# Attention with GpSimd's two sums split by the masked terms, and the previous layer's tail moved two units earlier

## The chip, the cores and the metric

One core of one Trainium2 chip runs the whole kernel. The metric is the device time in microseconds (us). Before the change three runs took 3908.57, 3914.38 and 3919.68 us; the median is 3914.38 us.

Engines are named as in the profile: PE (TensorE) with PEld (its weight loads), DVE (VectorE), ACT (ScalarE), POOL (GpSimd), SP (SyncE, which issues most DMAs).

## The reference

An adaptive layer norm is followed by six transformer layers on four sequences of 1024 tokens (D = 128, 16 heads of 8, hidden size 512), then by a second norm and a small mixture of experts. Nearly all time goes to the six layers:

```
smask[i, j] = (i & j) == 0                        # 1024 x 1024
def layer(h):
    q, k, v = h @ wq + bq, h @ wk + bk, h @ wv + bv        # 16 heads of 8
    scores = einsum(q, k) * scale * smask
    a = softmax(scores)                                    # masked scores are 0, not -inf
    h = ln(h + (a @ v) @ wo + bo, g1, be1)
    return ln(h + gelu(h @ w1 + b1) @ w2 + b2, g2, be2)
```

A masked score counts as exp(0 - max). So the denominator is a sum over allowed keys plus a count times exp(-max), and the output gets "masked terms": exp(-max) times the sum of the values of all masked keys.

## The kernel before, in words

Layer and sequence give 6 x 4 = 24 iterations of one loop, run one after the other. In each, the allowed pairs of the mask are packed into 24 **units** u0 to u23 of up to 128 x 1024 scores: eight for each of three sets (upper queries with lower keys, lower with lower, lower with upper). Each engine has its own instruction list, written out by hand, and waits on semaphores.

**Score phase.** For u0 to u23, PE multiplies a unit into one of two PSUM buffers (`ring`, L591; units alternate between them, so u+2 waits until u is copied), ACT copies it scaled into `score` (L837), and DVE folds it into running maxima in the PSUM tile `red` (L1042; the first unit of each of the first two sets is copied, L1039). Between the units stands the **tail** of the iteration before: its denominators, output projection, first layer norm, and feed-forward. Tables (`PE_SLOT`, `DVE_SLOT`, `ACT_SLOT`, `DEN_AFTER` and the like) say after which unit each engine does which step. The steps, in order: `den_by_token` (L553, L555: PE sums POOL's and DVE's partial sums by head), reciprocals (DVE L1110 to L1114), `spread` (PE L540), the normalising product (DVE L1120), project0 (PE L498), add_att (DVE L977), mean0, centre0 (DVE L919), square0, var0, log0 and rstd0 (ACT L742, L748), norm0, affine0 (ACT L754), up00 and up01 (PE L515) with gelu00 and gelu01 (ACT L801), down0 (PE L521), add_ffn0 (DVE L983), and the same again for the second half of the tokens (up10, gelu10, up11, gelu11, down1, add_ffn1).

**The middle.** DVE masks the row maxima (L1010), PE turns them to tokens and back (`rows_by_token` L572, `spread_rows` L563), with DVE's maximum by key block between (L1017, L1019), and DVE makes the shift operand (L1025), once for each half of the queries.

**Softmax phase.** For u0 to u23, DVE adds the shift (L1063), ACT takes the exponential (L849), PE multiplies by the values (L629). POOL sums the exponentials of u0 to u15 (L1271 for the first unit of a set, L1274); DVE those of u16 to u23, after its last shift (L1093, L1096). PE also spreads exp(-max) over lanes (L637), ACT copies that out (L861), and POOL multiplies it with the sums of masked values (L1260). The second layer norm of the tail and the three projections of the next iteration (PE L532, ACT L815, L819, L823) stand between units. SP reloads keys and values in the layout of the scores (16 DMAs each); the next iteration's first score unit waits for the keys.

Two points in time are used below. **D** is where the denominators by token are ready (start of L1110). **S** is the start of the first shift operand of an iteration (first L1025). Iteration 7 has S = 1121.10 us; the D before it is 1059.09 us, the D after it 1201.59 us.

Of the kernel before, what the change touches and what calls it, by code (L numbers as in the profile page):

```python
# [16 lines left out]
ALU = mybir.AluOpType  # L17
# [86 lines left out]
SET_UNITS = len(PACKED)  # L104
# [8 lines left out]
def adaln_kernel(nc, x_t, pe_t, wa, wb, lnf, c_t, wmod, w_gate, we1, we3, we2,  # L113
                 ident_c, sel_c, mean_c, neg_c, cnt_c, floor_c, ind_c,
                 h_dram, v_dram, out):
    with ExitStack() as ctx:
# [209 lines left out]
        def queries_of(ap, run):  # L326

            return view(ap, run[5], run[6])
# [7 lines left out]
                                for u in range(SUNITS)] for part in (POOLP, DVEP))  # L336


        DEN_AFTER, SPREAD_AFTER = 3, 5
        REC_AFTER, NORM_ATT_AFTER = 3, 5  # L340
        PE_SLOT = {7: ["project0"], 9: ["mean0"], 11: ["var0"], 15: ["up00"], 17: ["up01"], 20: ["down0"]}
        DVE_SLOT = {7: ["add_att"], 9: ["centre0"], 11: ["norm0"], 21: ["add_ffn0"]}
        ACT_SLOT = {9: ["square0"], 11: ["log0", "rstd0"], 13: ["affine0"], 16: ["gelu00"], 18: ["gelu01"]}
        PE_LATE = ("up10", "up11", "down1")
        ACT_LATE = ("gelu10", "gelu11")


        E8_AFTER, E0_AFTER, ETOK_AFTER = 1, 3, 4
        LOW_MAX_AFTER, ADD_FFN_AFTER, LOW_SHIFT_AFTER = 1, 3, 4
        MEAN_AFTER, CENTRE_AFTER, SQUARE_AFTER, VAR_AFTER = 4, 8, 7, 7  # L350
        RSTD_AFTER, NORM_AFTER, AFFINE_AFTER = 10, 13, 14
# [103 lines left out]
        def _(pe):  # L455
# [120 lines left out]
            def iteration(it, with_tail=True, with_next=True):  # L576


                pe.wait_ge(s_qev, it + 1)
                pe.wait_ge(s_kx, it * 256 + 256)  # L580
                for u in range(SUNITS):
                    if u >= 2:
                        pe.wait_ge(s_free, ONE + it * SUNITS + u - 1)
                    elif u == 1 and with_tail:
                        pe.wait_ge(s_dend, it * (len(DVEP) + 1))
                    pe.sem_inc(s_past, 1)
                    for g, low, col in UNITS[u]:
                        j, q, dims = SETS[g][0] * LOWS + low, SETS[g][1], query_dims(low)
                        for r in range(4):
                            rows, to = slice(32 * r, 32 * r + 32), slice(r % 2 * 64, r % 2 * 64 + 64)  # L590
                            last = mm(flat_like(ring[to, u % 2, :], r // 2 * HALF + col, dims), kd[rows, :, j],  # L591
                                      view(qry[rows, :], q * HALF, dims), start=True, stop=True)
                    last.then_inc(s_full, 1)
                    if with_tail:
                        if u == DEN_AFTER:
                            den_by_token(it - 1)
                        if u == SPREAD_AFTER:
                            spread(it - 1)
                        for step in PE_SLOT.get(u, ()):
# [10 lines left out]
                pe.wait_ge(s_mev, it * 2 + 2)  # L610
                rows_by_token(red, 0, s_rtr)
                if with_tail:
                    tail(it - 1, PE_LATE[1])
                pe.wait_ge(s_m, it * M_STEPS + 4)
                spread_rows(ring[:, 0, :], 0, s_mb)
                if with_tail:
                    tail(it - 1, PE_LATE[2])

                pe.wait_ge(s_vx, it * 256 + 256)
                for u in range(SUNITS):  # L620
                    if with_tail and u == SET_UNITS:
                        pe.wait_ge(s_lin, it * ITER_LN)
                    pe.wait_ge(s_exp, it * SUNITS + u + 1)
                    pe.sem_inc(s_past, 1)
                    for g, low, col in UNITS[u]:
                        j, q, dims = SETS[g][0] * LOWS + low, SETS[g][1], query_dims(low)
                        for t in range(4):
                            rows, to = slice(t % 2 * 64, t % 2 * 64 + 64), slice(32 * t, 32 * t + 32)
                            last = mm(view(acc[to, :], q * HALF, dims), vd[rows, t // 2, :, j],  # L629
                                      flat_like(score[rows, :], u * UNIT + t // 2 * HALF + col, dims),  # L630
                                      start=(j == 0), stop=((g, low) == LAST[q]), skip_group_check=True)
                    if u == SUNITS - 1:
                        last.then_inc(s_pv, 1)
                    if u == E8_AFTER:
                        pe.wait_ge(s_e8, it + 1)
                        for cols in TILE_COLS:
                            last = nc.tensor.transpose(red[:, cols], e8[:, cols], ident[:])  # L637
                        last.then_inc(s_e8t, 1)
                    if with_tail and u == MEAN_AFTER:
                        pe.wait_ge(s_e0, it + 1)  # L640
                        tail(it - 1, "mean2")
                    if with_tail and u == VAR_AFTER:
                        tail(it - 1, "var2")
                    if with_next and u == V_AFTER:
                        if with_tail:
                            pe.wait_ge(s_lnorm, it * ITER_LN + PRE_LN)
                        else:
                            pe.wait_ge(s_e0, it + 1)
                        project(it + 1, "v", red)
                    if with_next and u == K_AFTER:  # L650
                        pe.wait_ge(s_vev, ONE + it + 2)
                        project(it + 1, "k", red)
                    if with_next and u == Q_AFTER:
                        pe.wait_ge(s_kev, it + 2)
                        project(it + 1, "q", red)

            project(0, "v", ring[:, 0, :])
            project(0, "k", ring[:, 1, :])
# [10 lines left out]
            for step in PE_LATE + ("mean2", "var2"):  # L669
                tail(ITERS - 1, step)  # L670


# [57 lines left out]
        def _(act):  # L730
# [80 lines left out]
            def evacuate(n, name, src=red[:]):  # L811
# [17 lines left out]
            def iteration(it, with_tail=True, with_next=True):  # L829
# [10 lines left out]
                        for step in ACT_SLOT.get(u, ()):  # L840
                            tail(it - 1, step)

                if with_tail:
                    for step in ACT_LATE:
                        tail(it - 1, step)
# [41 lines left out]
            for step in ACT_LATE + ("square2", "log2", "rstd2", "affine2"):  # L887
                tail(ITERS - 1, step)

            base = PRE_LN + ITERS * ITER_LN  # L890
# [22 lines left out]
        def _(dve):  # L913
# [83 lines left out]
            def iteration(it, with_tail=True, with_next=True):  # L997
# [32 lines left out]
                for k, run in enumerate(MAXP):  # L1030
# [5 lines left out]
                    if low == 0 and g < 2:  # L1036
                        if g == 1 and not sides[0]:
                            dve.wait_ge(s_mev, it * 2 + 1)
                        V.tensor_copy(r, s).then_inc(s_max, 1)  # L1039
                    else:  # L1040
                        dve.wait_ge(s_max, base + newest[sides])
# [45 lines left out]
                for k, run in enumerate(DVEP):  # L1087
                    u, low, sides = run[:3]
                    if k == 0 or DVEP[k - 1][0] != u:
                        dve.wait_ge(s_exp, it * SUNITS + u + 1)  # L1090
                    s, r = scores_of(run), queries_of(ring[:, 1, :], run)
                    if low == 0:
                        V.tensor_copy(r, s).then_inc(s_dend, 1)  # L1093
# [5 lines left out]
                V.tensor_copy(q_t[:, 0, :], ring[:, 1, :]).then_inc(s_dend, 1)  # L1099

                dve.wait_ge(s_pv, ONE + it + 1)
                dve.wait_ge(s_ec, it + 1)
# [132 lines left out]
        def _(pool):  # L1235
# [6 lines left out]
            with pool.Fori(0, ITERS) as it:  # L1242
# [12 lines left out]
                                vt.rearrange("p (l j) -> p j l", l=LO)[:, ::-1, ::-1], ALU.subtract)\  # L1255
                    .then_inc(s_z, 1)

                pool.wait_ge(s_e0, it + 1)
                pool.wait_ge(s_z, zb + 11)
                P.tensor_tensor(n_t, ct, n_t, ALU.mult).then_inc(s_ec, 1)  # L1260

                base = it * len(POOLP)
                for k, run in enumerate(POOLP):
                    u, low = run[:2]
                    if k == 0 or POOLP[k - 1][0] != u:
                        pool.wait_ge(s_exp, it * SUNITS + u + 1)
                    if k:
# [83 lines left out]
```

## Time and profile before

| What | Value |
|---|---|
| median of three runs | 3914.38 us |
| the profiled execution | 3909.88 us, span 3908.0 us |
| PE, DVE, ACT, POOL busy | 75%, 71%, 49%, 40% of the span |
| PE's mean granted clock | 0.845 of full speed |
| L1042 DVE, maxima | 894.5 us, 4512 instructions |
| L1274 POOL, sums | 1024.3 us, 1776 instructions |

No engine is busy throughout: each waits for the others in turn. So the shares of busy time say little, and the kernel is read as a loop: which instruction releases which, and how long a turn takes. A timeline row gives start, duration, engine, line, operation, tiles, one shape, the number of merged instructions, and in brackets how long the engine had been idle and what ended that.

### The profile page before, as it was taken

Reading aid. Unit: us, or ns where it says so; the run is one execution under the profiler, and the core shown is the slowest. Engines: PE = TensorE matmul, PEld = TensorE weight load, DVE = VectorE, ACT = ScalarE, POOL = GpSimd, SP = SyncE. Lnnn points to the kernel's source line nnn. Section 1 sums busy time; section 2 is a strip of 40 time slices with the busy share of each in tenths; the row PEclk is TensorE's granted clock in tenths of the full one; section 3 lists DMA queues with packets and bytes.
Section 4 is the critical chain, followed back from the end, with each engine's and each line's share of the span. In section 5 each row is a group of like instructions: output and inputs, shape, how many; then the busy total and the mean of one; then the engine's idle time right before and its main releaser. Section 6 shows DMA issues by size and latency. Waiting matters only on the chain.

```text
span 3908.0 us, 111375 instructions
## 1 busy us (share of the span) xinstructions
PE 2946.0 (75%) x41404; PEld 2024.8 (52%) x41404; DVE 2755.7 (71%) x9831; ACT 1931.0 (49%) x2185; POOL 1544.6 (40%) x2118
## 2 busy tenths in 40 slices
PE   5677777777777877777778778777777777766599
PEld 3455555555555555555555555555555555543233
DVE  4877786786786786786786777777678678663544
ACT  4354564464563564554554555555446446446122
POOL 2524624623633632642642552552462462340000
PEclk8788888888888888888888888888888888877799
DMA  3101101100100110110110110110110110020000
GB/s 98 25 3 41 42 14 30 42 24 20 42 27 17 42 30 13 43 34 10 43 42 2 42 42 2 42 42 7 37 42 20 24 42 25 12 76 11 3 8 11
DMA packets 88207, 114.89 MB, mean 29 GB/s; under 512 B 62065, under 2 KB 65521, under 8 KB 87713
## 3 DMA queue, kind: packets, MB, share of 16 engines
q1 hardware_dynamic: 84256, 95.59, 9.2%
q10 hardware_dynamic: 3456, 12.58, 0.8%
q8 instruction: 326, 5.34, 0.6%
q14 instruction: 169, 1.38, 0.1%
HBM read 66.18 MB, written 29.36 MB: 24 GB/s over the span
## 4 chain that ended last, share of the span: by engine, by line
PE 35%; POOL 25%; issue 15%; DVE 13%; ACT 9%; POOLq 2%; DMA 1%; DVEq 0%; SPq 0%; ACTq 0%
POOL big L1274 23%; PE ring L591 9%; PE acc L521 5%; PE acc L553 4%; ACT score L837 4%; DVE red L1042 4%; PE acc L515 4%; PE ring L563 2%; PE acc L555 2%; PE acc L724 2%; DVE big L1019 2%; PE ring L713 1%; DVE big L1017 1%; PE ring L714 1%; POOL big L1271 1%
## 5 line engine op out<-in xcount | busy, mean ns | idle before, releaser
L1042 DVE TENSOR_TENSOR red<-red,score 128x128 f32<-128x128 f32 (+5 forms) x4512 | 894.5, 277 | 296.5 <-ACT score L837 288.1
L1274 POOL TENSOR_TENSOR big<-big,score 128x128 f32<-128x128 f32 (+4 forms) x1776 | 1024.3, 577 | 139.2
L837 ACT ACTIVATE score<-ring 128x1024 f32<-128x1024 f32 x576 | 553.8, 982 | 1016.2 <-PE ring L591 1012.3
L591 PE MATMUL ring<-big 32*64 32x64 f32 (+5 forms) x18432 | 789.1, 326 | 190.1 <-ACT score L837 89.4
L591 PEld LDWEIGHTS ring<-big 32*64 32x64 f32 x18432 | 665.9, 196 | 416.6 <-issue 409.4
L1063 DVE TENSOR_TENSOR score<-ring,score 128x128 f32<-128x128 f32 (+5 forms) x2736 | 773.2, 380 | 0.8
L1260 POOL TENSOR_TENSOR big<-big 128x1024 f32<-128x1024 f32 x24 | 58.3, 2428 | 1727.9 <-ACT big L861 1727.9
L629 PE MATMUL acc<-score,big 64*32 64x64 f32 (+5 forms) x18432 | 627.3, 287 | 134.2 <-ACT score L849 133.3
L629 PEld LDWEIGHTS acc<-score,big 64*32 64x32 f32 x18432 | 519.1, 154 | 329.5 <-issue 304.5
L849 ACT ACTIVATE score<-score 128x1024 f32<-128x1024 f32 x576 | 560.8, 1031 | 57.9 <-DVE score L1063 51.5
L1250 POOL TENSOR_TENSOR big<-big 128x512 f32<-128x512 f32 x240 | 304.4, 1269 | 71.7 <-DMA v_scratch<-big 49.7
L553 PE MATMUL acc<-sel,big 128*128 128x8 f32 x768 | 196.2, 362 | 180.1 <-POOL big L1274 180.1
L515 PE MATMUL acc<-att,wb_s 128*128 128x512 f32 x384 | 243.2, 766 | 83.6 <-ACT big L801 65.8
L553 PEld LDWEIGHTS acc<-sel,big 128*128 128x128 f32 x768 | 188.6, 332 | 183.4 <-POOL big L1274 183.4
L1096 DVE TENSOR_TENSOR ring<-ring,score 128x64 f32<-128x64 f32 (+4 forms) x1488 | 277.1, 272 | 3.5 <-DVE ring L1096 3.5
L801 ACT ACTIVATE big<-acc,wb_s 128x512 f32<-128x512 f32 x192 | 126.7, 686 | 279.5 <-PE acc L515 279.0
L1110 DVE TENSOR_TENSOR big<-acc,big 128x128 f32<-128x128 f32 x24 | 7.0, 292 | 337.8 <-PE acc L553 337.8
L563 PE MATMUL ring<-ident,big 128*128 128x128 f32 x384 | 82.8, 387 | 190.6 <-DVE big L1019 190.6
L563 PEld LDWEIGHTS ring<-ident,big 128*128 128x128 f32 x384 | 66.3, 202 | 228.8 <-issue 147.4
L521 PE MATMUL acc<-big,wb_s 128*128 128x512 f32 x384 | 183.3, 621 | 1.6 <-ACT big L801 1.6
L515 PEld LDWEIGHTS acc<-att,wb_s 128*128 128x128 f32 x384 | 85.3, 247 | 161.8 <-issue 154.5
L532 PE MATMUL red<-big,wa_s 128*128 128x512 f32 x280 | 154.9, 679 | 0.0
(189 smaller groups left out, 3104.4 us busy)
## 6 DMA issues: line engine op xcount, KB each, us to landing
big<-h_scratch SPq DMA_DIRECT2D x28, 512.0 KB, 3.9
wb_s<-in_wb SPq DMA_DIRECT2D x24, 581.0 KB, 4.9
v_scratch<-big SPq DMA_DIRECT2D x24, 512.0 KB, 3.2
big<-big SPq DMA_DIRECT2D x384, 32.0 KB
big<-v_scratch SPq DMA_DIRECT2D x384, 32.0 KB, 2.0
res<-h_scratch SPq DMA_DIRECT2D x24, 512.0 KB, 3.3
h_scratch<-att ACTq DMA_DIRECT2D x24, 512.0 KB, 4.8
wa_s<-in_wa SPq DMA_DIRECT2D x24, 193.5 KB, 2.5
```

What stands on the lines that cost most here:

```text
L515: mm(acc[:, c * HALF:(c + 1) * HALF], w1[:, 2 * p + c, :], att[:, t * HALF:(t + 1) * HALF], start=True, stop=True).then_inc(s_w1, 1)
L521: last = mm(DOWN_BANKS[t], w2[:, c, :], gl[:, c, :], start=(c == 0), stop=(c == FCH - 1))
L553: last = mm(acc[:, to:to + SIDE_HEADS], den[:, q, cols], sel[:], start=True, stop=q == 1)
L591: last = mm(flat_like(ring[to, u % 2, :], r // 2 * HALF + col, dims), kd[rows, :, j], view(qry[rows, :], q * HALF, dims), start=True, stop ...
L629: last = mm(view(acc[to, :], q * HALF, dims), vd[rows, t // 2, :, j], flat_like(score[rows, :], u * UNIT + t // 2 * HALF + col, dims), sta ...
L837: A(unit_view(score[:, u * UNIT:(u + 1) * UNIT], UNIT_COLS[u]), unit_view(ring[:, u % 2, :], UNIT_COLS[u]), ACT.Copy, scale=SCALE).then_in ...
L849: A(s, s, ACT.Exp).then_inc(s_exp, 1)
L1042: V.tensor_tensor(r, r, s, ALU.max).then_inc(s_max, 1)
L1063: last = V.tensor_tensor(s, queries_of(ring[:, SETS[u // SET_UNITS][1], :], run), s, ALU.add)
L1096: V.tensor_tensor(r, r, s, ALU.add).then_inc(s_dend, 1)
L1250: P.tensor_tensor(v[:, :, 1, :], v[:, :, 1, :], v[:, :, 0, :], ALU.add).then_inc(s_z, 1)
L1274: P.tensor_tensor(r, r, s, ALU.add).then_inc(s_den, 1)
```

## The change

- POOL sums u0 to u7 as soon as their exponentials come, then multiplies the masked terms, then sums u8 to u15. Before, the product stood first.
- The tail's steps stand two units earlier in the score phase (project0 after u5 and not u7, and so on), and both up products and both gelu steps of the second half are now between units. down1 stays in the middle.
- The middle has another order on PE: the second `rows_by_token` comes before the first `spread_rows`, and the second `spread_rows` behind the first unit of the softmax phase.
- DVE's sums of u16 to u23 go to `red` and no longer to `ring[:, 1]`; the next iteration's projections go to `ring[:, 1]` and no longer to `red`.

```diff
-        DEN_AFTER, SPREAD_AFTER = 3, 5
-        REC_AFTER, NORM_ATT_AFTER = 3, 5
-        PE_SLOT = {7: ["project0"], 9: ["mean0"], 11: ["var0"], 15: ["up00"], 17: ["up01"], 20: ["down0"]}
...
-        PE_LATE = ("up10", "up11", "down1")
-        ACT_LATE = ("gelu10", "gelu11")
+        DEN_AFTER, SPREAD_AFTER = 1, 3
+        REC_AFTER, NORM_ATT_AFTER = 1, 3
+        PE_SLOT = {5: ["project0"], 7: ["mean0"], 9: ["var0"], 13: ["up00"], 15: ["up01"], 17: ["down0"], 19: ["up10"],
+                   21: ["up11"]}
+        DVE_SLOT = {5: ["add_att"], 7: ["centre0"], 9: ["norm0"], 17: ["add_ffn0"]}
...
-        E8_AFTER, E0_AFTER, ETOK_AFTER = 1, 3, 4
+        LOW_SPREAD_AFTER, E8_AFTER, E0_AFTER, ETOK_AFTER = 0, 2, 4, 5
@@ PE, score phase @@
-                    elif u == 1 and with_tail:
-                        pe.wait_ge(s_dend, it * (len(DVEP) + 1))
@@ PE, middle @@
-                if with_tail:
-                    tail(it - 1, PE_LATE[0])
                 pe.wait_ge(s_free, ONE + it * SUNITS + SUNITS)
+                pe.wait_ge(s_mev, it * 2 + 2)
+                rows_by_token(red, 0, s_rtr)
                 pe.wait_ge(s_m, it * M_STEPS + 2)
                 spread_rows(ring[:, 1, :], 1, s_mb)
...
                 if with_tail:
-                    tail(it - 1, PE_LATE[2])
+                    tail(it - 1, "down1")
@@ PE, softmax phase @@
+                    if u == LOW_SPREAD_AFTER:
+                        pe.wait_ge(s_m, it * M_STEPS + 4)
+                        spread_rows(ring[:, 0, :], 0, s_mb)
...
-                        project(it + 1, "v", red)
+                        pe.wait_ge(s_b, it * 2 + 2)
+                        project(it + 1, "v", ring[:, 1, :])
@@ DVE, sums of the upper units @@
-                    s, r = scores_of(run), queries_of(ring[:, 1, :], run)
+                    s, r = scores_of(run), queries_of(red[:], run)
@@ POOL @@
-                pool.wait_ge(s_e0, it + 1)
-                pool.wait_ge(s_z, zb + 11)
-                P.tensor_tensor(n_t, ct, n_t, ALU.mult).then_inc(s_ec, 1)
...
                     u, low = run[:2]
+                    if u == SET_UNITS and POOLP[k - 1][0] != u:
+                        pool.wait_ge(s_e0, it + 1)
+                        pool.wait_ge(s_z, zb + 11)
+                        P.tensor_tensor(n_t, ct, n_t, ALU.mult).then_inc(s_ec, 1)
```

POOL's list in the loop, before, from the last step on the values (L1253) on; L1260 is the masked product, L1271 and L1274 are the sums of u0 and u1:

```order
L1253 TENSOR_TENSOR big<-big 128x1024
L1258 REGISTER_ALU
L1259 REGISTER_ALU
L1260 TENSOR_TENSOR big<-big 128x1024
L1266 ISA
L1271 TENSOR_TENSOR big<-score,one 128x1024
```

The same place after the change (two lines of the file fewer, so L1253 is now L1251 and L1271 is L1269):

```order
L1251 TENSOR_TENSOR big<-big 128x1024
L1264 ISA
L1269 TENSOR_TENSOR big<-score,one 128x1024
L1264 REGISTER_ALU
L1266 ISA
```

The product has left the head of the list; it stands 37 sums further on, as L1262 ahead of u8.

ACT's list before, from affine0 (L754) to the first exponential's table load; L837 are the copies of units, L801 the gelu steps, and a `2x304` copy is u15 or u23:

```order
L754 ACTIVATE att<-big,wb_s 128x512 x2
L837 ACTIVATE score<-ring 128x1024
L837 ACTIVATE score<-ring 128x2x304
L837 ACTIVATE score<-ring 128x1024
L801 ACT_TABLE_LOAD
L801 ACTIVATE big<-acc,wb_s 128x512 x2
L837 ACTIVATE score<-ring 128x1024 x2
L801 ACTIVATE big<-acc,wb_s 128x512 x2
L837 ACTIVATE score<-ring 128x1024 x4
L837 ACTIVATE score<-ring 128x2x304
L801 ACTIVATE big<-acc,wb_s 128x512 x4
L849 ACT_TABLE_LOAD
```

After (L750, L833, L797 and L842 are the same lines):

```order
L750 ACTIVATE att<-big,wb_s 128x512 x2
L833 ACTIVATE score<-ring 128x1024 x3
L797 ACT_TABLE_LOAD
L797 ACTIVATE big<-acc,wb_s 128x512 x2
L833 ACTIVATE score<-ring 128x2x304
L833 ACTIVATE score<-ring 128x1024
L797 ACTIVATE big<-acc,wb_s 128x512 x2
L833 ACTIVATE score<-ring 128x1024 x4
L797 ACTIVATE big<-acc,wb_s 128x512 x2
L833 ACTIVATE score<-ring 128x1024 x2
L797 ACTIVATE big<-acc,wb_s 128x512 x2
L833 ACTIVATE score<-ring 128x2x304
```

The last four gelu instructions stood behind u23's copy; now two stand behind u20 and two behind u22, ahead of u23's copy, and the table load of the exponential follows that copy.

PE's list before, from the end of u23 to the first products with the values (L629); L515 are up10 and up11, L521 is down1:

```order
L572 MATMUL ring<-ident,big 128x128 x8
L515 MATMUL acc<-att,wb_s 128x512 x2
L563 MATMUL ring<-ident,big 128x128 x8
L572 MATMUL red<-ident,big 128x128 x8
L515 MATMUL acc<-att,wb_s 128x512 x2
L563 MATMUL ring<-ident,big 128x128 x8
L521 MATMUL acc<-big,wb_s 128x512 x4
L629 MATMUL acc<-score,big 32x512 x4
```

After (L629 is L621):

```order
L572 MATMUL ring<-ident,big 128x128 x8
L572 MATMUL red<-ident,big 128x128 x8
L563 MATMUL ring<-ident,big 128x128 x8
L521 MATMUL acc<-big,wb_s 128x512 x4
L621 MATMUL acc<-score,big 32x512 x4
L563 MATMUL ring<-ident,big 128x128 x8
```

Both up products have left the middle, and the second transposition of maxima (L563) now follows the first product with the values.

## Rows read from the trace of the kernel before

**Rows 1.** The page, chain that ended last, by line
```profile
POOL big L1274 23%; PE ring L591 9%; PE acc L521 5%; PE acc L553 4%; ACT score L837 4%; DVE red L1042 4%; PE acc L515 4%; PE ring L563 2%; PE acc L555 2%; PE acc L724 2%; DVE big L1019 2%; PE ring L713 1%; DVE big L1017 1%; PE ring L714 1%; POOL big L1271 1%
```
**Rows 2.** Waits: engine, line, waited for: total us, times, longest
```profile
PE acc L553 <- POOL big L1274: 180.1, 24, 23.2
DVE res L983 <- PE acc L521: 80.9, 25, 13.9
```
**Rows 3.** Timeline of POOL, iteration 7: masked product, and last sums
```profile
1136.26 2.43 POOL L1260 TENSOR_TENSOR big<-big 128x1024 f32<-128x1024 f32 x1 [71.47 <-ACT big L861]
...
1167.04 24.05 POOL L1274 TENSOR_TENSOR big<-big,score 128x512 f32<-128x512 f32 x37
```
**Rows 4.** The line L1260 over the run: count, ns min/median/max, first and last start
```profile
L1260 POOL TENSOR_TENSOR big<-big x24: 2409/2426/2462, 133.5 to 3433.1; 128x1024 f32<-128x1024 f32 x24
```
**Rows 5.** Timeline of PE: first and last rows of den_by_token before D
```profile
1048.65 0.59 PE L553 MATMUL acc<-sel,big 128*128 128x8 f32 x2 [6.64 <-POOL big L1274]
...
1055.50 3.56 PE L553 MATMUL acc<-sel,big 128*128 128x8 f32 x16
```
**Rows 6.** Timeline of ACT after S = 1121.10: table load and first two exponentials
```profile
1125.49 1.28 ACT L849 ACT_TABLE_LOAD   x1
1126.78 2.00 ACT L849 ACTIVATE score<-score 128x1024 f32<-128x1024 f32 x2
```
**Rows 7.** Timeline of ACT in the last tail, a table load behind a wait
```profile
3520.34 1.28 ACT L801 ACT_TABLE_LOAD   x1 [2.21 <-PE acc L515]
```
**Rows 8.** Timeline of DVE from S on: shift operand, u0 and u1, maxima, add_ffn1
```profile
1121.10 1.23 DVE L1025 SCALAR_TENSOR_TENSOR ring<-ring,neg 128x1024 f32<-128x1024 f32 x1 [2.12 <-PE ring L563]
1122.37 2.61 DVE L1063 TENSOR_TENSOR score<-ring,score 128x1024 f32<-128x1024 f32 x6
...
1126.15 1.22 DVE L1019 TENSOR_TENSOR big<-big 128x1024 f32<-128x1024 f32 x1
...
1132.00 0.75 DVE L983 SCALAR_TENSOR_TENSOR res<-acc,wb_s,att 128x512 f32<-128x512 f32 x1 [1.78 <-PE acc L521]
```
**Rows 9.** Timeline of POOL at 913.5 and 916.1 us: the same operation twice
```profile
913.47 1.26 POOL L1250 TENSOR_TENSOR big<-big 128x512 f32<-128x512 f32 x1
...
916.16 1.80 POOL L1250 TENSOR_TENSOR big<-big 128x512 f32<-128x512 f32 x1
```
**Rows 10.** Timeline of DVE at 916.1 us
```profile
916.13 0.69 DVE L1114 COPY big<-big 128x1024 f32<-128x1024 f32 x1
```
**Rows 11.** Timeline of DVE, score phase: u8 begins, centre0, sixteen maxima, last mask
```profile
1072.83 1.28 DVE L1039 COPY red<-score 128x512 f32<-128x512 f32 x2
...
1075.60 1.27 DVE L919 TENSOR_TENSOR res<-res,acc 128x512 f32<-128x512 f32 x2
1078.58 3.34 DVE L1042 TENSOR_TENSOR red<-red,score 128x256 f32<-128x256 f32 x16 [1.70 <-ACT score L837]
...
1115.36 1.22 DVE L1010 TENSOR_TENSOR big<-red,neg 128x1024 f32<-128x1024 f32 x1
```
**Rows 12.** Timeline of ACT in the score phase: log0's table load, affine0
```profile
1079.39 1.28 ACT L742 ACT_TABLE_LOAD   x1
...
1086.01 1.53 ACT L754 ACTIVATE att<-big,wb_s 128x512 f32<-128x512 f32 x2
```
**Rows 13.** Timeline of PE in the score phase: units, up01, down0, up10
```profile
1078.91 2.65 PE L591 MATMUL ring<-big 32*64 32x256 f32 x72
...
1095.68 3.58 PE L515 MATMUL acc<-att,wb_s 128*128 128x512 f32 x4 [2.77 <-ACT big L801]
...
1102.99 3.70 PE L521 MATMUL acc<-big,wb_s 128*128 128x512 f32 x8
...
1112.21 1.96 PE L515 MATMUL acc<-att,wb_s 128*128 128x512 f32 x4 [0.51 <-DVE res L983]
```
**Rows 14.** Timeline of PE: the next iteration's first score units
```profile
1178.31 6.00 PE L591 MATMUL ring<-big 32*64 32x512 f32 x104 [3.29 <-issue]
```
**Rows 15.** Window inside den_by_token: stretch, PE busy, granted clock, DMA share and GB/s
```profile
1049.00:1058.00 9.00, 9.00 (x44) 0.50 0.00 0
```

More of the change, by code:

```diff
@@ L336, in adaln_kernel @@
                                 for u in range(SUNITS)] for part in (POOLP, DVEP))
-        DEN_AFTER, SPREAD_AFTER = 3, 5
-        REC_AFTER, NORM_ATT_AFTER = 3, 5
-        PE_SLOT = {7: ["project0"], 9: ["mean0"], 11: ["var0"], 15: ["up00"], 17: ["up01"], 20: ["down0"]}
-        DVE_SLOT = {7: ["add_att"], 9: ["centre0"], 11: ["norm0"], 21: ["add_ffn0"]}
-        ACT_SLOT = {9: ["square0"], 11: ["log0", "rstd0"], 13: ["affine0"], 16: ["gelu00"], 18: ["gelu01"]}
-        PE_LATE = ("up10", "up11", "down1")
-        ACT_LATE = ("gelu10", "gelu11")
-        E8_AFTER, E0_AFTER, ETOK_AFTER = 1, 3, 4
+        DEN_AFTER, SPREAD_AFTER = 1, 3
[3 more added lines that the diff above has]
+        DVE_SLOT = {5: ["add_att"], 7: ["centre0"], 9: ["norm0"], 17: ["add_ffn0"]}
+        ACT_SLOT = {7: ["square0"], 9: ["log0", "rstd0"], 11: ["affine0"], 14: ["gelu00"], 16: ["gelu01"], 20: ["gelu10"],
+                    22: ["gelu11"]}
+        LOW_SPREAD_AFTER, E8_AFTER, E0_AFTER, ETOK_AFTER = 0, 2, 4, 5
         LOW_MAX_AFTER, ADD_FFN_AFTER, LOW_SHIFT_AFTER = 1, 3, 4
@@ L604, in iteration @@
                 rows_by_token(ring[:, 0, :], 1, s_rtr)
-                if with_tail:
-                    tail(it - 1, PE_LATE[0])
                 pe.wait_ge(s_free, ONE + it * SUNITS + SUNITS)
+                pe.wait_ge(s_mev, it * 2 + 2)
+                rows_by_token(red, 0, s_rtr)
                 pe.wait_ge(s_m, it * M_STEPS + 2)
                 spread_rows(ring[:, 1, :], 1, s_mb)
-                pe.wait_ge(s_mev, it * 2 + 2)
-                rows_by_token(red, 0, s_rtr)
                 if with_tail:
[L613 to L616, printed above, removed]
-                    tail(it - 1, PE_LATE[2])
+                    tail(it - 1, "down1")
                 pe.wait_ge(s_vx, it * 256 + 256)
@@ L648, in iteration @@
                             pe.wait_ge(s_e0, it + 1)
-                        project(it + 1, "v", red)
+                        pe.wait_ge(s_b, it * 2 + 2)
+                        project(it + 1, "v", ring[:, 1, :])
                     if with_next and u == K_AFTER:
                         pe.wait_ge(s_vev, ONE + it + 2)
-                        project(it + 1, "k", red)
+                        project(it + 1, "k", ring[:, 1, :])
                     if with_next and u == Q_AFTER:
                         pe.wait_ge(s_kev, it + 2)
-                        project(it + 1, "q", red)
+                        project(it + 1, "q", ring[:, 1, :])
             project(0, "v", ring[:, 0, :])
@@ L668, in _ @@
                     tail(ITERS - 1, step)
-            for step in PE_LATE + ("mean2", "var2"):
+            for step in ("down1", "mean2", "var2"):
                 tail(ITERS - 1, step)
@@ L809, in tail, with evacuate @@
                             .then_inc(s_hst, 16)
-            def evacuate(n, name, src=red[:]):
+            def evacuate(n, name, src=ring[:, 1, :]):
                 if name == "v":
@@ L841, in iteration @@
                             tail(it - 1, step)
-                if with_tail:
-                    for step in ACT_LATE:
-                        tail(it - 1, step)
                 for u in range(SUNITS):
@@ L886, in _ @@
                     tail(ITERS - 1, step)
-            for step in ACT_LATE + ("square2", "log2", "rstd2", "affine2"):
+            for step in ("square2", "log2", "rstd2", "affine2"):
                 tail(ITERS - 1, step)
@@ L1038, in iteration @@
                             dve.wait_ge(s_mev, it * 2 + 1)
+                        if g == 0 and not sides[0] and with_tail:
+                            dve.wait_ge(s_dend, it * (len(DVEP) + 1))
                         V.tensor_copy(r, s).then_inc(s_max, 1)
@@ L1090, in iteration @@
                         dve.wait_ge(s_exp, it * SUNITS + u + 1)
-                    s, r = scores_of(run), queries_of(ring[:, 1, :], run)
+                    s, r = scores_of(run), queries_of(red[:], run)
                     if low == 0:
+                        if with_tail:
+                            dve.wait_ge(s_lnorm, it * ITER_LN + PRE_LN)
+                        dve.wait_ge(s_e0, it + 1)
                         V.tensor_copy(r, s).then_inc(s_dend, 1)
@@ L1098, in iteration @@
                 dve.wait_ge(s_dend, base + len(DVEP))
-                V.tensor_copy(q_t[:, 0, :], ring[:, 1, :]).then_inc(s_dend, 1)
+                V.tensor_copy(q_t[:, 0, :], red[:]).then_inc(s_dend, 1)
                 dve.wait_ge(s_pv, ONE + it + 1)
```

## The prediction
> **What bounds the kernel now.** I read the chain of waits first. Its largest line is POOL's sum of exponentials, 23% of the span [rows 1], though POOL is busy only 40% of it: one stretch of POOL's work per iteration stands on the path. The list of waits says where it is waited for: den_by_token on PE, 180.1 us over 24 iterations, 7.5 us each [rows 2]. Then the timelines of one iteration. A turn of the loop has two parts, from S to the next D and from D to the next S, and I take each from iteration 7: S = 1121.10 [rows 8], POOL's last sum ends at 1167.04 + 24.05 = 1191.09 = S + 70.0 [rows 3], D follows 10.5 us later at S + 80.5; the D before S was at 1055.50 + 3.56 = 1059.06 [rows 5], so D to S is 62.0. That turn is 142.5 us. Over the run the masked product starts from 133.5 to 3433.1, 23 turns of 143.46 us [rows 4]; the difference is in turns where add_ffn1 waits longer for down1: DVE waits 80.9 us for it in 25 waits [rows 2].
>
> From S to D POOL decides: it sits idle until the masked product can start, at S + 15.2, then works without a gap for 54.8 us [rows 3]. From D to S no engine decides alone: the tail's chain runs through PE, DVE and ACT, and the 20 units left share the same engines.
>
> **S to D after the change.** POOL no longer waits for the masked product's operand but for the first exponential. u0's shift takes about half of the 2.61 us of u0 and u1 [rows 8], so it is done at S + 2.5. In the trace of before gelu11 holds ACT until S + 4.4 and the table load ends the way to u0's exponential at S + 6.7 [rows 6]. With gelu11 gone from the middle ACT is free, but its table load costs the same 1.28 us, and it does not go ahead of the wait: in the last tail ACT stood idle 2.21 us for PE and only then loaded [rows 7]. So u0's exponential ends at 2.5 + 0.1 + 1.28 + 1.05 = S + 4.95. POOL works the same 54.8 us from S + 5.1, and would end at S + 59.9. It is not starved: the units after the first cost it 24.05 / 7 = 3.4 us each [rows 3], and two exponentials take 2.00 us [rows 6].
>
> One cost is new. In the trace POOL's L1250 takes 1.26 us, but 1.80 us where it started 0.03 us after DVE's copy L1114 of 0.69 us [rows 9, 10]: POOL was held for 0.54 us, 78% of DVE's instruction. In the changed order POOL's first sum starts at S + 5.1, just behind DVE's L1019, which starts at 1126.15 = S + 5.05 and takes 1.22 us [rows 8]. Its cost lies between nothing, if only copies do this, and 1.2 us or a little more if it holds for all of it; I take 78% of 1.22, 0.95 us, by the nearest row. The Trainium skill (SBUF — State Buffer, section "Who interferes with whom") says that a VectorE instruction with two SBUF inputs takes a read port that GpSimd's reads need, and that the later one stands fully still; L1019 is of that kind. By the rule the term would be 1.2 us and the sum 6 us higher; of this kind of instruction the trace of before has none beside POOL's sums.
>
> So POOL ends at S + 60.9, and D is 10.5 us behind, at S + 71.4. The other conditions of den_by_token are earlier: add_ffn1 no longer waits 1.78 us [rows 8], because down1 now runs before u0's product and not behind the second transposition; so the next score units start at about 1.8 us less than 1178.31 - 1121.10 = 57.2 [rows 14], at S + 55.4, and the two that stand ahead of den_by_token need some 3.5 us, until S + 58.9. The other new places of transposes and the other banks have their operands earlier than they are wanted and cost nothing; DVE's new waits (own sums, own norm) are met when it arrives. Cover there is 2 us: if u1 came later than S + 60.9 it would set D.
>
> **D to S after the change.** Here the change costs. Twenty-two units and not twenty are left behind D, and up10, up11, gelu10, gelu11 join them. Times from D, before and after:
> - centre0 starts at 16.5 before [rows 11]. DVE has done u4 to u7, the mask, and 2.8 us of u8 and u9 (1072.83 to 1075.60). Now it does u2 and u3 instead, sixteen maxima of 3.34 us, and waits some 0.4 us for u3's copy: 17.5.
> - From centre0 to affine0's end ACT's list is the same in length (two squares, two copies, log and rstd with two table loads, two copies, affine): before it ends at 28.5 [rows 12], now at 29.5. up00, two units of PE, a copy, gelu00 and up01 follow in the same pattern, with a little more waiting for u10's and u11's copies; up01 before ends at 1099.26 = 40.2 [rows 13], now at 41.6.
> - Before, PE had u18 to u20 to do while gelu01 ran and began down0 at 43.9 [rows 13]. Now it has u16 and u17, u16's copy stands ahead of gelu01, gelu01 ends at 45.2, and down0 runs from 45.4 to 49.1.
> - Before, three units were left then and one up product. Now six units are left and two up products: three pairs of units at 2.65 or less [rows 13], two products at 1.96, and about 0.9 us of waiting for gelu10: u23 is multiplied by 61.4. ACT does gelu11 before u23's copy, which so ends at 63.1. DVE has then only u23's eight maxima left, 1.7 us by the sixteen of 3.34, and the mask starts at 64.8, against 56.3 before [rows 11].
> - From the mask to S nothing changes: 5.7 us. S is at D + 70.5 against 62.0.
>
> **The sum.** A turn is 71.4 + 70.5 = 141.9 us against 143.46: 1.56 us less, 36 us over 23 turns. After the last S there is one more S to D, 71.4 against 80.2, 9 us. So 3909.9 - 45 = 3865 us. The profiled execution is 4.5 us below the median of 3914.4; I leave the sum as it is: 3865.
>
> **The rivals.**
> A. POOL is not held by L1019. For it: L1019 is no copy, and only a copy is seen to hold POOL. Against: that one case [rows 9, 10]. It gives 24 times 0.95 less: 3842.
>
> B. PE's clock in den_by_token. Before, PE has idled 6.64 us when it begins, and the granted clock is 0.50 inside it [rows 5, 15], 1.2 GHz. Now two units of dense products stand directly ahead of it, and a part of it can run at 2.4 GHz. If a third of its 10.4 us does, 1.7 us a turn are saved: 3865 - 24 x 1.7 = 3824. Against it: den_by_token's own matmuls did not raise the clock [rows 15], and the two units start after an idle stretch too. The Trainium skill (TensorE: Matmul & The Clock Gate, section "What's actually happening") says that activity lifts the throttle and idling brings it back; by that B depends on whether the two units count as enough.
>
> C. Slower. PE now waits 1.4 us for gelu01 before down0, and before that 2.8 us for gelu00. After its wait of 2.77 us up01 took 3.58 us where up10, after 0.51 us of waiting, took 1.96 for as many columns [rows 13]: half speed. If the new wait has the same effect, down0 takes about 3.5 us more, and nothing hides it, since up10 needs add_ffn0. A turn then costs 145.4: 3865 + 23 x 3.5 = 3945. It decides from 45 / 23 = 2.0 us a turn on; there the gain is used up. Against it: 1.4 us is half of the wait that slowed up01, and up10 ran fast behind its short one.
>
> D. No change. D to S grows by 10 and not by 8.5, since every step from var0 to up01 waits for a copy that stands behind ACT's table loads, and I have taken these waits from another set of units. 1.5 us a turn is all that is missing: 3900.
>
> **How the numbers follow.** My forecast has 0.38, A 0.20, B 0.14, C 0.13, D 0.15. The likeliest is 3865. The range takes in A and B below and D and half of the way to C above, with some 2 in 10 outside: 3810 to 3925. This kernel's runs let a difference of 0.3% be told, 12 us. Faster by more than that (below 3903): the forecast, A, B and a little of D, 0.74; within it 0.13; slower 0.13.
>
> **What would show it.** In the changed profile POOL's first sum should start at S + 5 and its last end near S + 61; PE should hardly wait for POOL ahead of den_by_token (7.5 us before); D to S should be near 70. POOL's first L1269 at 1.9 us would speak for A, at 2.8 for my term. A granted clock of 1.00 inside den_by_token would be B; a down0 of over 5 us would be C. I am wrong if D to S grows by more than 10 us, or if u1 or DVE's sums, and not POOL, set D.

## The result, and the profile after

Four runs of the changed kernel took 3809.9 to 3814.4 us, median 3811.3; the kernel before, beside them, had a median of 3915.5. The ratio is 0.9737 with a 95% interval of 0.972 to 0.9754: 2.6% faster. The forecast was faster by 45 us, with a range from 3810; the median lies just inside that range, but the gain is 104 us, more than twice the forecast.

I measured both parts of a turn in both traces, from the starts of DVE's lines (L1110 and L1025 before, L1108 and L1018 after), as means over iterations 1 to 22:

| us from S | before | forecast | after |
|---|---|---|---|
| u0's exponential ends | 6.9 | 4.95 | 3.58 |
| POOL's last sum ends | 70.7 | 60.9 | 59.4 |
| den_by_token starts | 70.7 | 60.9 | 59.65 |
| den_by_token's length | 10.45 | 10.5 | 9.64 |
| D to the next S | 62.3 | 70.5 | 70.25 |
| the turn | 143.5 | 141.9 | 139.5 |

The chain that ended last has less than half as much of POOL's sums in it as before [rows 1] (the page of the changed kernel, the same part):

```profile
POOL big L1272 10%; PE ring L589 8%; DVE score L1058 7%; PE acc L515 5%; DVE red L1037 4%; PE acc L553 3%; PE acc L621 3%; ACT score L833 3%; PE acc L521 2%; PE acc L720 2%; ACT score L842 2%; ACT big L797 2%; POOL big L1248 2%; PE acc L555 2%; PE ring L709 2%
```

The waits that answer to [rows 2]: den_by_token waits 33.9 us for POOL in the whole run, not 180.1, and in 9 turns, not in all 24; add_ffn1 waits about 35 us less for down1.

```profile
DVE res L976 <- PE acc L521: 46.3, 25, 12.3
PE acc L553 <- POOL big L1272: 33.9, 9, 13.3
```

ACT's timeline at the end of a score phase (iteration 7, S = 1099.29) shows the first term that I had wrong. u23's copy is followed at once by the exponential's table load, which needs no time later: the exponential itself starts 8.4 us after it, behind u0's shift. Compare [rows 6].

```profile
1091.46 0.69 ACT L833 ACTIVATE score<-ring 128x608 f32<-128x608 f32 x1
1092.17 1.28 ACT L842 ACT_TABLE_LOAD   x1
1101.82 1.06 ACT L842 ACTIVATE score<-score 128x1024 f32<-128x1024 f32 x1 [8.37 <-DVE score L1058]
```

POOL's timeline of the same iteration answers to [rows 3]. It starts at S + 3.66, and the masked product now stands between the sums. The first 37 sums take 25.22 us, 0.96 more than the second 37:

```profile
1102.95 1.90 POOL L1269 TENSOR_TENSOR big<-score,one 128x1024 f32<-128x1024 f32 x1 [67.63 <-ACT score L842]
1104.93 25.22 POOL L1272 TENSOR_TENSOR big<-big,score 128x512 f32<-128x512 f32 x37
1130.10 2.39 POOL L1262 TENSOR_TENSOR big<-big 128x1024 f32<-128x1024 f32 x1
1132.45 1.89 POOL L1269 TENSOR_TENSOR big<-score,one 128x1024 f32<-128x1024 f32 x1
1134.42 24.26 POOL L1272 TENSOR_TENSOR big<-big,score 128x512 f32<-128x512 f32 x37
```

DVE's timeline beside them: the maximum with the floor takes 1.59 us (L1012; L1019 before, 1.22 [rows 8]) and the product for the masked weights 1.28 (L1070), where L1075 before took 0.42 to 0.49.

```profile
1104.34 1.59 DVE L1012 TENSOR_TENSOR big<-big 128x1024 f32<-128x1024 f32 x1
...
1113.35 1.28 DVE L1070 TENSOR_TENSOR big<-big,cnt 128x128 f32<-128x128 f32 x1
```

The third place is den_by_token. Its 10.45 us of before [rows 5, 15] are now 10.45 in 12 of iterations 1 to 22 and 7.3 to 9.7 in the others. In the 12 long ones the granted clock is 0.50 from start to end, as in all of before; in nine of the ten short ones it is 1.00 at the start. Windows of PE inside two of them, first that behind iteration 1 (7.70 us), then that behind iteration 2 (10.44 us); columns are the stretch, PE busy, granted clock, DMA share, GB/s:

```profile
321.00:323.00 2.00, 2.00 (x19) 1.00 0.26 58
323.00:325.00 2.00, 2.00 (x15) 0.74 0.32 71
325.00:328.00 3.00, 3.00 (x15) 0.50 0.41 104
459.00:461.00 2.00, 2.00 (x17) 0.50 0.34 77
461.00:463.00 2.00, 2.00 (x11) 0.50 0.31 67
463.00:466.00 3.00, 3.00 (x16) 0.50 0.52 150
```

In 2 us at a clock of 1.00 there are 19 of its matmuls, in 2 us at 0.50 only 11 (the window from 459.00 still has the end of u1 in it).

Last, PE's timeline at the end of the score phase, which answers to [rows 13]. D was at 1029.01, so down0 starts at D + 45.3, forecast 45.4; it waits 1.27 us for gelu01 and runs at full speed, so rival C did not come. The two up products stand between the last pairs of units, and PE waits 1.08 us for gelu10.

```profile
1070.45 2.61 PE L589 MATMUL ring<-big 32*64 32x512 f32 x40
1074.33 3.70 PE L521 MATMUL acc<-big,wb_s 128*128 128x512 f32 x8 [1.27 <-ACT big L797]
1077.96 2.41 PE L589 MATMUL ring<-big 32*64 32x256 f32 x64
1080.30 1.98 PE L515 MATMUL acc<-att,wb_s 128*128 128x512 f32 x4
1082.21 2.63 PE L589 MATMUL ring<-big 32*64 32x256 f32 x72
1085.92 1.96 PE L515 MATMUL acc<-att,wb_s 128*128 128x512 f32 x4 [1.08 <-ACT big L797]
1087.81 2.41 PE L589 MATMUL ring<-big 32*64 32x128 f32 x80
```

### The profile page after: what moved, and what is told of

It is laid out like the page before. It is cut to its first block, busy times and chain, and to the rows that moved or that the text cites. A ratio compares the mean times of both kernels' runs of the same rounds, so it can differ in the third digit from the quotient of the medians.

```text
span 3808.1 us, 111487 instructions
## 1 busy us (share of the span) xinstructions
PE 2964.1 (78%) x41404; PEld 2002.3 (53%) x41404; DVE 2799.8 (74%) x9831; ACT 1920.9 (50%) x2185; POOL 1566.4 (41%) x2118
## 4 chain that ended last, share of the span: by engine, by line
PE 33%; issue 21%; DVE 19%; POOL 13%; ACT 12%; POOLq 1%; DVEq 1%; ACTq 0%; DMA 0%
POOL big L1272 10%; PE ring L589 8%; DVE score L1058 7%; PE acc L515 5%; DVE red L1037 4%; PE acc L553 3%; PE acc L621 3%; ACT score L833 3%; PE acc L521 2%; PE acc L720 2%; ACT score L842 2%; ACT big L797 2%; POOL big L1248 2%; PE acc L555 2%; PE ring L709 2%
## 5 line engine op out<-in xcount | busy, mean ns | idle before, releaser
L1272 POOL TENSOR_TENSOR big<-big,score 128x128 f32<-128x128 f32 (+4 forms) x1776 | 1051.2, 592 | 139.2
L833 ACT ACTIVATE score<-ring 128x1024 f32<-128x1024 f32 x576 | 556.3, 982 | 953.1 <-PE ring L589 950.1
L589 PE MATMUL ring<-big 32*64 32x64 f32 (+5 forms) x18432 | 769.6, 320 | 155.0 <-issue 81.7
L589 PEld LDWEIGHTS ring<-big 32*64 32x64 f32 x18432 | 648.4, 195 | 417.2 <-issue 407.4
L621 PE MATMUL acc<-score,big 64*32 64x64 f32 (+5 forms) x18432 | 655.7, 291 | 190.1 <-ACT score L842 180.3
L842 ACT ACTIVATE score<-score 128x1024 f32<-128x1024 f32 x576 | 567.6, 1035 | 387.3 <-DVE score L1058 382.2
L1269 POOL TENSOR_TENSOR big<-score,one 128x1024 f32<-128x1024 f32 x48 | 91.2, 1901 | 1607.4 <-ACT score L842 1607.4
L621 PEld LDWEIGHTS acc<-score,big 64*32 64x32 f32 x18432 | 532.5, 154 | 384.6 <-issue 358.6
L515 PE MATMUL acc<-att,wb_s 128*128 128x512 f32 x384 | 233.0, 738 | 100.9 <-ACT big L797 94.3
L1094 DVE TENSOR_TENSOR red<-red,score 128x64 f32<-128x64 f32 (+4 forms) x1488 | 277.2, 271 | 1.5
L521 PE MATMUL acc<-big,wb_s 128*128 128x512 f32 x384 | 196.5, 659 | 29.8 <-ACT big L797 29.8
L553 PE MATMUL acc<-sel,big 128*128 128x8 f32 x768 | 187.1, 350 | 34.2 <-POOL big L1272 33.9
L515 PEld LDWEIGHTS acc<-att,wb_s 128*128 128x128 f32 x384 | 77.7, 224 | 173.6 <-issue 163.6
L532 PE MATMUL ring<-big,wa_s 128*128 128x512 f32 x284 | 146.2, 639 | 19.2 <-DMA big<-h_scratch 19.2
L732 ACT ACTIVATE big<-res 128x512 f32<-128x512 f32 x96 | 58.9, 635 | 184.0 <-DVE res L912 184.0
L521 PEld LDWEIGHTS acc<-big,wb_s 128*128 128x128 f32 x384 | 78.8, 217 | 116.7 <-issue 82.1
L1108 DVE TENSOR_TENSOR big<-acc,big 128x128 f32<-128x128 f32 x24 | 7.0, 292 | 173.4 <-PE acc L553 173.4
L1034 DVE COPY red<-score 128x512 f32<-128x512 f32 x96 | 61.8, 689 | 96.1 <-ACT score L833 96.0
```

The lines of the kernel that those rows point to most:

```text
L515: mm(acc[:, c * HALF:(c + 1) * HALF], w1[:, 2 * p + c, :], att[:, t * HALF:(t + 1) * HALF], start=True, stop=True).then_inc(s_w1, 1)
L521: last = mm(DOWN_BANKS[t], w2[:, c, :], gl[:, c, :], start=(c == 0), stop=(c == FCH - 1))
L553: last = mm(acc[:, to:to + SIDE_HEADS], den[:, q, cols], sel[:], start=True, stop=q == 1)
L833: A(unit_view(score[:, u * UNIT:(u + 1) * UNIT], UNIT_COLS[u]), unit_view(ring[:, u % 2, :], UNIT_COLS[u]), ACT.Copy, scale=SCALE).then_in ...
L842: A(s, s, ACT.Exp).then_inc(s_exp, 1)
L1272: P.tensor_tensor(r, r, s, ALU.add).then_inc(s_den, 1)
```

## The experiments

My theory after the result (T): a turn is the later of POOL's last sum and the last unit ahead of den_by_token, plus den_by_token, plus D to S; the forecast missed the place of the table load and the clock in den_by_token. The rivals are named with each run. Terms are means over iterations 1 to 22, from S where not said otherwise, in the profiled run; for e5, e6 and e7 that run lies 7 to 8 us above the median of its row.

| run | median us | ratio to before, interval | POOL ends | den starts | its length | D to S | turn |
|---|---|---|---|---|---|---|---|
| changed | 3811.3 | 0.974, 0.972 to 0.975 | 59.4 | 59.65 | 9.64 | 70.25 | 139.5 |
| e1_load_held | 3843.4 | 0.982, 0.979 to 0.984 | 60.8 | 61.9 | 8.76 | 70.7 | 141.3 |
| e2_pool_order_only | 3701.1 | 0.946, 0.944 to 0.948 | 62.2 | 64.5 | 7.63 | 62.75 | 134.9 |
| e3_pool_order_undone | 4038.0 | 1.031, 1.029 to 1.033 | 68.1 | 68.2 | 10.45 | 70.7 | 149.4 |
| e4_den_u3 | 3655.5 | 0.933, 0.931 to 0.935 | 59.4 | 62.9 | 8.12 | 61.9 | 132.9 |
| e5_max_in_psum | 3816.1 | 0.976, 0.974 to 0.977 | 58.5 | 59.2 | 10.21 | 70.8 | 140.2 |
| e7_filler_before_den | 3905.5 | 0.998, 0.997 to 0.999 | 70.9 | 70.95 | 9.96 | 62.8 | 143.7 |
| e4_den_u2 | 3644.9 | 0.932, 0.930 to 0.933 | 59.5 | 61.3 | 7.96 | 63.2 | 132.5 |
| e4_den_u4 | 3653.1 | 0.934, 0.932 to 0.936 | 59.4 | 64.1 | 7.58 | 61.4 | 133.1 |
| e6_up_late | 3699.7 | 0.945, 0.942 to 0.947 | 59.5 | 60.3 | 8.96 | 65.9 | 135.2 |
| e8_den_u2_max_in_psum | 3614.4 | 0.923, 0.921 to 0.925 | 58.5 | 60.1 | 7.81 | 63.2 | 131.1 |

**e1: the table load behind the wait, as forecast.**

```diff
                     act.wait_ge(s_shift, it * SUNITS + u + 1)
+                    if u == 0:
+                        act.wait_ge(s_b, it * 2 + 1)
```

> The changed kernel, but ACT's table load for the exponential is held behind u0's shift by a second wait (on the shift operand, long met), as the prediction had assumed. Theory T (a turn is the later of POOL's last sum and u1's end, plus den_by_token, plus D to S): u0's exponential ends at S + 4.9 and not S + 3.58, POOL ends at S + 60.7 and not S + 59.4, D is 1.0 to 1.3 us later in each of 24 turns: 3835 to 3843 us against 3811. Rival R1 (the load's place is not what the prediction missed; u1 or something else sets D anyway): below 3820.

ACT's timeline of e1, where iteration 7 has S = 1106.55: the load now stands behind 10.06 us of idling, and the first exponential ends at S + 4.94, where the forecast had 4.95.

```profile
1098.39 0.69 ACT L833 ACTIVATE score<-ring 128x608 f32<-128x608 f32 x1
1109.14 1.28 ACT L844 ACT_TABLE_LOAD   x1 [10.06 <-DVE score L1060]
1110.43 2.02 ACT L844 ACTIVATE score<-score 128x1024 f32<-128x1024 f32 x2
```

32 us of the changed kernel's gain hang on the place of this one instruction. The second wait is what moves it: with one wait the load is free and the exponential waits, with two the first wait becomes an instruction ahead of the load (e1's L842, in each of the 24 turns). R1's time is out, but a part of R1 is true: in e1 not POOL but u1 sets den_by_token in nearly every turn, and PE waits for POOL in 3 turns only:

```profile
PE acc L553 <- POOL big L1274: 24.0, 3, 13.3
```

The late load holds up the next iteration's units as well as POOL: they start at S + 58.3 and not 56.0. So den_by_token starts 2.2 us later than in the changed kernel, and D 1.3 us, since den_by_token took 0.9 us less; D to S took 0.4 more. That T's sum came out to within a microsecond (3843.4 against 3835 to 3843) is in part luck.

**e2 and e3: POOL's order alone, and all but it.**

```diff
 # e2: the kernel before, POOL
-                pool.wait_ge(s_e0, it + 1)
-                pool.wait_ge(s_z, zb + 11)
-                P.tensor_tensor(n_t, ct, n_t, ALU.mult).then_inc(s_ec, 1)
...
+                    if u == SET_UNITS and POOLP[k - 1][0] != u:
+                        pool.wait_ge(s_e0, it + 1)
+                        pool.wait_ge(s_z, zb + 11)
+                        P.tensor_tensor(n_t, ct, n_t, ALU.mult).then_inc(s_ec, 1)
```

e3 is the changed kernel with these lines the other way.

> The kernel before with one part of the change alone: POOL sums u0 to u7 first and multiplies the masked terms second. Theory T: gelu11 and the load still end u0's exponential at S + 6.9, POOL ends at S + 62.7 and not S + 70.7; den_by_token stays behind u3, whose end at S + 64.9 now sets it; D to S stays 62.3. A turn is 64.9 + 10.45 + 62.3 = 137.7 us, the whole 3765 to 3780 us: less than the complete change. Rival R2 (POOL's earlier end is worth something only with the tail moved up, since the tail behind u3 and not POOL sets the turn): 3880 to 3915.

> The changed kernel with POOL's product first again, all else as changed. Theory T: POOL starts behind ACT's copy at S + 13.6 and ends at S + 68.5, D to S stays 70.3: a turn of 149.2 us, 4020 to 4045 us, slower than before. Rival R3 (the moved tail and the shorter middle bring part of the gain by themselves): 3850 to 3900.

e3 came out as T says, 4038 us: without POOL's order the rest of the change costs 3.1%. e2 shows the opposite: POOL's order alone gives 5.4%, twice the whole change, and 65 us more than T gave it. R2 and R3 fall. The 65 us are den_by_token: four units stand directly ahead of it, u3's end and no longer POOL starts it, as T said, and it takes 7.63 us on average. PE's timeline of e2, first units, then first and last rows of den_by_token, 7.08 us in all. Its rows of two matmuls take 0.37 us, until the clock is down again; the single line below them is such a row of before, at a clock of 0.50, with 0.57:

```profile
1120.48 6.00 PE L591 MATMUL ring<-big 32*64 32x512 f32 x104 [3.32 <-issue]
1126.40 0.39 PE L553 MATMUL acc<-sel,big 128*128 128x8 f32 x2
1126.65 0.37 PE L555 MATMUL acc<-sel,big 128*128 128x8 f32 x2
...
1130.00 3.55 PE L553 MATMUL acc<-sel,big 128*128 128x8 f32 x16
```

```profile
1049.10 0.57 PE L555 MATMUL acc<-sel,big 128*128 128x8 f32 x2
```

**e4: the new order of POOL, the tail where it was.** The three runs differ in the tables alone (here behind u3); DVE's and ACT's tables move in the same way, and gelu10 and gelu11 stand ahead of the first exponential.

```diff
-        DEN_AFTER, SPREAD_AFTER = 1, 3
+        DEN_AFTER, SPREAD_AFTER = 3, 5
...
-        PE_SLOT = {5: ["project0"], 7: ["mean0"], 9: ["var0"], 13: ["up00"], 15: ["up01"], 17: ["down0"], 19: ["up10"],
-                   21: ["up11"]}
...
+        PE_SLOT = {7: ["project0"], 9: ["mean0"], 11: ["var0"], 15: ["up00"], 17: ["up01"], 20: ["down0"]}
+        PE_LATE = ("up10", "up11", "down1")
...
@@ PE, middle @@
                 rows_by_token(ring[:, 0, :], 1, s_rtr)
+                if with_tail:
+                    for step in PE_LATE[:-1]:
+                        tail(it - 1, step)
...
```

> The changed kernel's POOL order, banks and transposes, but the tail's steps behind the units where they stood before (den_by_token behind u3, project0 behind u7, ... down0 behind u20), and up10 and up11 one after the other behind the first transposition of maxima, ahead of the second, with gelu10 and gelu11 ahead of the first exponential. Theory T: POOL ends at S + 59.4, u3 at S + 63, D at S + 73.4, D to S is 62.3 again: 135.7 us a turn, 3715 to 3735 us. Rival R4 (two up products and two gelu steps in the middle hold the first exponential or S back, as much as the two units ahead of them gain): 3790 to 3820.

> As e4_den_u3 with every step of the tail one unit earlier (den_by_token behind u2). Theory T: den_by_token starts at u2's end, S + 61.2, some 1.7 us earlier than in e4_den_u3 (62.9); D to S grows by 2 to 4 us from 61.9, since one more unit and its waits stand behind D: 3660 to 3700 us against 3655. Rival: the earlier D is kept: 3610 to 3640.

> As e4_den_u3 with every step of the tail one unit later (den_by_token behind u4). Theory T: den_by_token starts at u4's end, S + 64.5, and D to S shrinks by 1.5 to 2 us from 61.9, so about the same: 3645 to 3665 us. Rival: the tail's chain, not the units, sets D to S, which stays 61.9: 3690 us.

D to S is 61.9 again in e4_den_u3: the tail's move is what lengthened it. R4 falls: with both up products in the middle S comes no later behind D than before (61.9 against 62.3). T's time was 60 us too high (3715 to 3735), again by den_by_token, with 8.12 us and not 10.45. Behind u2, u3 or u4 the time is the same within 0.3%, and the intervals overlap: den_by_token's start moves from S + 61.3 to 64.1, D to S from 63.2 to 61.4. For u2 the time, 3645 us, lies between T's 3660 to 3700 and the rival's 3610 to 3640; for u4, 3653 us is T's.

**e6: which part of the move costs.** The changed kernel with the up products and gelu steps in the middle, as in e4, and den_by_token behind u1 as changed; down0 stands one unit later and add_ffn0 two.

> The changed kernel with up10, up11, gelu10 and gelu11 taken out from between the units into the middle (one after the other behind the first transposition, as in e4_den_u3) and down0 and add_ffn0 behind u18 and u19; den_by_token and all else stay behind u1 as changed. It tells which part of the moved tail costs the 8 us by which D to S grew. Theory T1 (the up products and gelu steps between the last units): D to S falls from 70.3 to 64 to 66, 3660 to 3705 us. Theory T2 (den_by_token and the norm two units earlier, so 22 units behind D): D to S stays at 68 to 70, 3765 to 3815 us.

D to S falls from 70.25 to 65.9, as T1 had it. So 4.3 of the 8 us are the up and gelu steps between the last units, with down0's place, and the other 4.0 (65.9 to e4_den_u3's 61.9) the two units moved behind D, for which D comes 1.7 us earlier (S + 69.25 against 70.98). PE's timeline of e6 at the end of the score phase: five units run without a break behind down0, both up products follow, and the second transposition (`red`) still waits for DVE's mask.

```profile
1052.22 6.40 PE L589 MATMUL ring<-big 32*64 32x256 f32 x184
1058.75 1.09 PE L572 MATMUL ring<-ident,big 128*128 128x128 f32 x8
1059.68 1.88 PE L515 MATMUL acc<-att,wb_s 128*128 128x512 f32 x4
1062.44 1.96 PE L515 MATMUL acc<-att,wb_s 128*128 128x512 f32 x4 [0.87 <-ACT big L800]
1065.25 1.06 PE L572 MATMUL red<-ident,big 128*128 128x128 f32 x8 [0.86 <-DVE big L1009]
```

**e5 and e8: does DVE hold POOL up?**

```diff
-                    V.tensor_reduce(m_tok[:, tok], blocks(src), AX_X, ALU.max).then_inc(s_m, 1)
+                    found = m_tok[:, tok] if q else ring[:, 0, 0:TOK_HEADS // 2]
+                    V.tensor_reduce(found, blocks(src), AX_X, ALU.max).then_inc(s_m, 1)
                     dve.wait_ge(s_m, first + 1)
-                    V.tensor_tensor(blocks(q_t[:, q, :]), spread_lanes(m_tok[:, tok], LO),
+                    V.tensor_tensor(blocks(q_t[:, q, :]), spread_lanes(found, LO),
```

> The changed kernel; DVE's maxima by key block of the lower queries go to PSUM (ring bank 0, 64 columns) and not to SBUF, so that the maximum with the floor (L1012), which now runs beside POOL's first sums, has one SBUF input and not two. Theory T (POOL and DVE hold each other up when DVE has two SBUF inputs): this instruction takes 1.22 us again and not 1.59, POOL's first 37 sums take some 0.5 us less than 25.2, a turn is 0.4 to 0.6 us shorter: 3797 to 3803 us. Rival R5 (the longer times there have another cause): the same durations as in the changed kernel, 3808 to 3814.

The mechanism is there. DVE's timeline of e5, then POOL's: with one operand in PSUM the instruction takes 1.22 us again, and POOL's first 37 sums 24.34 and not 25.22.

```profile
1107.57 1.22 DVE L1013 TENSOR_TENSOR big<-ring,big 128x1024 f32<-128x1024 f32 x1
```

```profile
1108.16 24.34 POOL L1273 TENSOR_TENSOR big<-big,score 128x512 f32<-128x512 f32 x37
```

But the time did not fall: 3816 against 3811, with overlapping intervals. POOL ends 0.9 us earlier, but u1 now sets den_by_token (PE waits for POOL in 4 turns), so it starts only 0.5 us earlier, and then it takes 10.21 us on average and not 9.64: the granted clock takes this back. D to S is 0.5 us longer, too; why is open. The Trainium skill (SBUF — State Buffer, "Who interferes with whom") says that a VectorE instruction with two SBUF inputs contends with a GpSimd instruction that reads SBUF, and one with at most one SBUF input, outside the 2-port modes, does not. The durations agree (1.59 against 1.22, 25.22 against 24.34).

> e4_den_u2, the fastest so far, with e5's change (maxima by key block in PSUM). Theory T: POOL ends 0.9 us earlier, but u2's end and not POOL sets den_by_token there, so the time is that of e4_den_u2 within its spread, 3635 to 3650 us. Rival: DVE's 0.4 us and POOL's 0.9 us come through: 3615 to 3630.

Here my expectation was wrong: 3614 us, 31 less than e4_den_u2 and at the lower end of the rival's 3615 to 3630. u2's end sets den_by_token, as T said, but the next score units start at S + 55.1 and not 56.6. The traces show how DVE's shorter instruction gets there: add_ffn1 ends 0.4 us earlier, the logarithm of the second norm starts 0.9 us earlier, and the copy of the next keys ends 1.4 us earlier. e8 is the fastest kernel of this study, 7.7% faster than before and 5.2% faster than the change.

**e7: the clock by itself.**

```diff
                         if u == DEN_AFTER:
+                            pe.wait_ge(s_fin, ONE + (it - 1) * 2 + 1)
+                            pe.wait_ge(s_wb, (it - 1) * 16 + 16)
+                            for _ in range(4):
+                                mm(acc[:, HALF:SEQ], wo, wb_s[:, D:D + HID], start=True, stop=True)
                             den_by_token(it - 1)
```

> The kernel before, with four unneeded products of 128 x 512 columns on PE, into the upper half of acc (overwritten later), between u3 and den_by_token, in the 6.6 us in which PE there waits for POOL. Theory B (den_by_token's 10.45 us are those of the lower clock, and dense products directly ahead of it give a part of it the higher one): den_by_token takes 7.6 to 9 us, D comes 1.5 to 2.8 us earlier, 24 times: 3845 to 3880 us. Rival (the clock falls at once with den_by_token's narrow products, and e2's and e4's shorter ones have another reason): 10.4 us, 3910 to 3925.

Between the two expectations, 5 us below before, and so inconclusive in its size: den_by_token fell below 10.4 us in 10 of 22 iterations, to 7.9 at best, where before it was 10.45 in all of them; the mean is 9.96. So work directly ahead of it can lift its clock, but often it does not last into den_by_token. The other runs agree: where three to five units ran ahead of it without POOL's long wait between (e2, the three e4 runs, e8), it took less than 9.9 us in every one of iterations 1 to 22; where two did (changed, e1, e5, e6), it took the full 10.45 in 12, 8, 19 and 10 of the 22. What decides a single turn was not settled.

## Why the prediction was wrong, point by point

- **POOL bounds S to D.** Half right. Its run from the first exponential on, the 0.9 us by which DVE holds it up (55.7 us of POOL from start to end, against 54.8; 0.95 forecast), and the shrinking of PE's wait came as forecast. But the 2 us of cover for u1 were not there: u1 ended at S + 59.2 on average (58.9 forecast), only 0.2 us ahead of POOL, and set den_by_token in 11 of iterations 1 to 22, which the forecast had named as a sign of being wrong. It cost 0.27 us a turn. In e1, with the load where the forecast had it, u1 ended at S + 61.8 and not at 58.9. Rival A is refuted by e5, although its sign came: POOL's first L1269 took 1.90 us. POOL had started 1.4 us earlier, so DVE's instruction fell beside the sums behind it.
- **The step that failed: "its table load costs the same 1.28 us, and it does not go ahead of the wait".** I read that from a load in the last tail that stood behind PE [rows 7]. That gelu step has two waits in the kernel (`s_lout`, `s_w1`), and in the trace of before one of them is an instruction of its own (L800), 0.05 us ahead of the load. The exponential has one wait, and its load runs ahead in the idle time. The trace of before had a row for that, too, the first load of the run, whose activation has one wait:

```profile
0.75 1.28 ACT L774 ACT_TABLE_LOAD   x1 [0.75 <-PEq L1340]
10.09 0.20 ACT L774 ACTIVATE score<-score 128x4 f32<-128x4 f32 x1 [8.06 <-DMA score<-in_pe_t]
```

  The late load made POOL end 1.4 us later in the forecast than on the chip, 33 us over 24 turns; e1, which puts the load where I had it, is 32 us slower, by u1 as much as by POOL.
- **den_by_token at 10.5 us.** Mis-sized: 9.64, at the higher clock in part (rival B, which I had as a case apart with 0.14). Less 0.27 us of waiting for u1, that is 0.6 us a turn, some 14 us in all. e2 and e4 show that it can be much more.
- **D to S.** Right to a quarter of a us: 70.25 against 70.5, 6 us in all. The walk through centre0, affine0, up01 and down0 held, and rivals C and D did not come.
- The three terms give 33 + 14 + 6 = 53, POOL's remaining 0.1 us a turn 3: 56, against the 54 us between 3865 and 3811.
- **What I did not weigh.** The forecast saw that the tail's move costs 8 us a turn, but took the change as one piece: whether POOL's gain needed the move was not asked. It did not, as e2 and e4 show.

## What to carry to other kernels

Give each part of a change its own sum over a turn: here one part was worth more than the whole, and the other undid half of it. A load or other preparation is priced from a row with the same waits, not only the same operation. And a step of narrow matmuls can gain from standing directly behind dense ones: its length hung on the clock that was left over. It does not always gain: behind two units it took its full length in many turns here.

## What the runs showed of the hardware

- An activation table load with a single wait on the activation ran ahead of that wait (8.4 us ahead in the changed kernel); with a second wait in e1 it stood behind, and the first exponential ended 1.36 us later.
- den_by_token's matmuls of 8 columns took 10.45 us at a granted clock of 0.50, and 7.70 in a turn that began at 1.00 and ended at 0.50; in no turn of before did they raise the clock themselves (0.50 throughout).
- A DVE instruction of two SBUF inputs beside POOL's sums took 1.59 us and not 1.22, and POOL's 37 sums 25.2 and not 24.3; with one input in PSUM they took 1.22 and 24.3.
